# Folding the query and key scales into the rotation tables, and re-ordering the norm and the small loads of a feed-forward layer

## The diff under test

Three things change. The query and key scales are multiplied into the four rotation tables once per layer; in the loop the scale multiply and the half-swapping copy go, and the second table multiply reads its halves swapped. In the feed-forward the small loads are issued ahead of W2, and land in the buffer HG, which is used later for its own purpose. The statistics of chunk c+1 are broadcast before W1 of chunk c, and its HN is normed after W1 of chunk c and ahead of the additions that follow W2 of chunk c. A scratch row (TMPr) is also merged into another (RSr).

```diff
@@ layer_att, ahead of the loop over tiles
+        for tab, qsofs in (("Aq", 0), ("Bq", 0), ("Ak", 512), ("Bk", 512)):
+            E("ve", lambda e, tab=tab, qsofs=qsofs: e.tensor_tensor(
+                rope[:, rp[tab]:rp[tab] + NT * DH].rearrange("p (t n) -> p t n", t=NT),
+                rope[:, rp[tab]:rp[tab] + NT * DH].rearrange("p (t n) -> p t n", t=NT),
+                Aqs[:, qsofs:qsofs + DH].unsqueeze(1).broadcast_to((128, NT, DH)),
+                op=OP.mult),
+              wait=[db_rope])
@@ layer_att, in the loop, for queries and for keys
-                    seg(f16b[:, sl]), pq[:, qsofs:qsofs + 512],
+                    seg(f16a[:, sl]), pq[:, qsofs:qsofs + 512],
                     stat[:, statsl].unsqueeze(2).broadcast_to((128, HEADS, DH)),
                     op=OP.mult))
-                E("ve", lambda e, sl=sl, qsofs=qsofs: e.tensor_tensor(
-                    f16a[:, sl], f16b[:, sl], Aqs[:, qsofs:qsofs + 512], op=OP.mult))
-                E("ve", lambda e, sl=sl: e.tensor_copy(
-                    f16b[:, sl].rearrange("p (h u n) -> p h u n", h=HEADS, u=2),
-                    f16a[:, sl].rearrange("p (h u n) -> p h u n",
-                                          h=HEADS, u=2)[:, :, ::-1, :]))
                 E("ve", lambda e, sl=sl, Atab=Atab, t=t: e.tensor_tensor(
                     seg(f16c[:, sl]), seg(f16a[:, sl]), ropeslice(Atab, t), op=OP.mult))
                 E("ve", lambda e, sl=sl, Btab=Btab, t=t: e.tensor_tensor(
-                    seg(f16b[:, sl]), seg(f16b[:, sl]), ropeslice(Btab, t), op=OP.mult))
+                    f16b[:, sl].rearrange("p (h u n) -> p h u n", h=HEADS, u=2),
+                    f16a[:, sl].rearrange("p (h u n) -> p h u n",
+                                          h=HEADS, u=2)[:, :, ::-1, :],
+                    ropeslice(Btab, t).rearrange("p h (u n) -> p h u n", u=2),
+                    op=OP.mult))
@@ layer_ffn, the loads
-        lgst = self.sb(stF, "lgst" + L, [8, 128])
...
+        lgst = HG[0:8, 0:128]
+        lbst = HG[0:8, 128:256]
+        b1ast = HG[0:22, 256:384]
+        b1gst = HG[0:22, 384:512]
...
-        for pc in range(21):
-            E("ge", lambda e, pc=pc, l=l: e.dma_start(
-                out=W2i[:, 1024 * pc:1024 * (pc + 1)],
...
         ds_done = (ds, C[ds])
+        for pc in range(21):
+            E("ge", lambda e, pc=pc, l=l: e.dma_start(
+                out=W2i[:, 1024 * pc:1024 * (pc + 1)],
...
@@ layer_ffn, the chunks
+        def emit_bc(cn):
             w = [("ve", ve_rows)]
-            if c > 0:
-                w.append(("ve", C["ve"]))
+            if cn == 1:
+                w.append(("ve", ve_bc_evac[0]))
+            elif cn >= 2:
+                w.append(("ve", ve_x3[4 * cn - 6]))
...
             E("ve", lambda e: e.tensor_copy(BCr[:], pB[:]), wait=[("pe", pe_bc)])
+            ve_bc_evac[cn] = C["ve"]
+
+        def emit_hnorm(cn):
             for j in range(DJ):
...
+            ve_hn_by_c[cn] = C["ve"]
+
+        emit_bc(0)
+        emit_hnorm(0)
+        for c in range(4):
+            if c < 3:
+                emit_bc(c + 1)
+            ve_hn = ve_hn_by_c[c]
+            HNc = HN
...
+            if c < 3:
+                emit_hnorm(c + 1)
             for tt in range(4):
                 t = 4 * c + tt
...
+                if tt % 2 == 0 and (c + 1) in ve_bc_evac:
+                    w.append(("ve", ve_bc_evac[c + 1]))
```

More of the change, by code:

```diff
@@ L450, in layer_att @@
         ds_done = (ds, C[ds])
+        rp = {"Aq": 0, "Bq": NT * DH, "Ak": 2 * NT * DH, "Bk": 3 * NT * DH}
         E("ge", lambda e: e.memset(Av[:], 1.0), wait=[("ve", self.xt_ready)])
@@ L471, in layer_att @@
           wait=[("pe", pe_ks)])
+        for tab, qsofs in (("Aq", 0), ("Bq", 0), ("Ak", 512), ("Bk", 512)):
[5 more added lines that the diff above has]
+              wait=[db_rope])
         ve_qs2 = C["ve"]
-        rp = {"Aq": 0, "Bq": NT * DH, "Ak": 2 * NT * DH, "Bk": 3 * NT * DH}
         def ropeslice(tab, t):
@@ L816, in layer_ffn @@
         MUr = self.sb(stF, "MUr" + L, [1, 512], F32)
-        TMPr = self.sb(stF, "TMPr" + L, [1, 512], F32)
         RSr = self.sb(stF, "RSr" + L, [1, 512], F32)
@@ L820, in layer_ffn @@
         BCr = self.sb(stF, "BCr" + L, [128, 1024])
-        lgst = self.sb(stF, "lgst" + L, [8, 128])
-        lbst = self.sb(stF, "lbst" + L, [8, 128])
-        b1ast = self.sb(stF, "b1ast" + L, [22, 128])
-        b1gst = self.sb(stF, "b1gst" + L, [22, 128])
+        lgst = HG[0:8, 0:128]
+        lbst = HG[0:8, 128:256]
+        b1ast = HG[0:22, 256:384]
+        b1gst = HG[0:22, 384:512]
         lgc = self.sb(stF, "lgc" + L, [128, 8], F32)
@@ L841, in layer_ffn @@
         gate_w = [("ve", self.xt_ready)]
-        for pc in range(21):
-            E("ge", lambda e, pc=pc, l=l: e.dma_start(
-                out=W2i[:, 1024 * pc:1024 * (pc + 1)],
[L845 to L850, removed]
         E("ge", lambda e, l=l: e.dma_start(
             out=lgst[:], in_=self.dlg[l].rearrange("(j p) -> j p", p=128)),
-          inc=[(ds, 16)], dma=True)
+          wait=gate_w, inc=[(ds, 16)], dma=True)
         E("ge", lambda e, l=l: e.dma_start(
@@ L873, in layer_ffn @@
         ds_done = (ds, C[ds])
+        for pc in range(21):
+            E("ge", lambda e, pc=pc, l=l: e.dma_start(
+                out=W2i[:, 1024 * pc:1024 * (pc + 1)],
+                in_=self.dw2[l, 128 * pc:128 * (pc + 1), :]),
+              inc=[(d2, 16)], dma=True)
+        E("ge", lambda e, l=l: e.dma_start(
+            out=W2i[0:42, 21 * 1024:22 * 1024], in_=self.dw2[l, 2688:2730, :]),
+          inc=[(d2, 16)], dma=True)
+        d2_done = (d2, C[d2])
         def trsmall(e):
@@ L912, in layer_ffn @@
               wait=[("pe", pe_st)])
-            E("ve", lambda e: e.tensor_tensor(TMPr[:], MUr[:], MUr[:], op=OP.mult))
+            E("ve", lambda e: e.tensor_tensor(RSr[:], MUr[:], MUr[:], op=OP.mult))
             E("ve", lambda e: e.scalar_tensor_tensor(
-                TMPr[:], pR[0:1, 512:1024], 1.0 / D, TMPr[:],
+                RSr[:], pR[0:1, 512:1024], 1.0 / D, RSr[:],
                 op0=OP.mult, op1=OP.subtract))
-            E("ve", lambda e: e.tensor_scalar(TMPr[:], TMPr[:], 1e-5, None, op0=OP.add))
+            E("ve", lambda e: e.tensor_scalar(RSr[:], RSr[:], 1e-5, None, op0=OP.add))
             ve_vr = C["ve"]
-            E("se", lambda e: e.activation(RSr[:], TMPr[:], AF.Ln), wait=[("ve", ve_vr)])
+            E("se", lambda e: e.activation(RSr[:], RSr[:], AF.Ln), wait=[("ve", ve_vr)])
             E("se", lambda e: e.activation(RSr[:], RSr[:], AF.Exp, scale=-0.5))
@@ L939, in layer_ffn, with bc @@
         sub = 0
-        for c in range(4):
+        ve_hn_by_c = {}
+        ve_bc_evac = {}
+        def emit_bc(cn):
             w = [("ve", ve_rows)]
-            if c > 0:
-                w.append(("ve", C["ve"]))
-            def bc(e, c=c):
+            if cn == 1:
+                w.append(("ve", ve_bc_evac[0]))
+            elif cn >= 2:
+                w.append(("ve", ve_x3[4 * cn - 6]))
+            def bc(e, cn=cn):
                 e.matmul(pB[:, 0:512], self.cones[0:1, :],
-                         Frb[0:1, 512 * c:512 * (c + 1)], start=True, stop=True)
+                         Frb[0:1, 512 * cn:512 * (cn + 1)], start=True, stop=True)
                 ins = e.matmul(pB[:, 512:1024], self.cones[0:1, :],
-                               Frb[0:1, 2048 + 512 * c:2048 + 512 * (c + 1)],
+                               Frb[0:1, 2048 + 512 * cn:2048 + 512 * (cn + 1)],
                                start=True, stop=True)
@@ L954, in layer_ffn @@
             E("ve", lambda e: e.tensor_copy(BCr[:], pB[:]), wait=[("pe", pe_bc)])
+            ve_bc_evac[cn] = C["ve"]
+        def emit_hnorm(cn):
             for j in range(DJ):
-                ofs = self.xtcol(j, 512 * c) - (1 if j >= 4 else 0)
+                ofs = self.xtcol(j, 512 * cn) - (1 if j >= 4 else 0)
                 E("ve", lambda e, ofs=ofs: e.tensor_tensor(
-                    self.scr[0][:, 0:512], self.XT[:, ofs:ofs + 512], BCr[:, 0:512],
-                    op=OP.mult))
+                    self.scr[0][:, 0:512], self.XT[:, ofs:ofs + 512],
+                    BCr[:, 0:512], op=OP.mult))
                 E("ve", lambda e: e.tensor_tensor(
-                    self.scr[0][:, 0:512], self.scr[0][:, 0:512], BCr[:, 512:1024],
-                    op=OP.add))
+                    self.scr[0][:, 0:512], self.scr[0][:, 0:512],
+                    BCr[:, 512:1024], op=OP.add))
                 E("ve", lambda e, j=j: e.scalar_tensor_tensor(
-                    HN[:, 512 * j:512 * (j + 1)], self.scr[0][:, 0:512], lgc[:, j:j + 1],
+                    HN[:, 512 * j:512 * (j + 1)], self.scr[0][:, 0:512],
+                    lgc[:, j:j + 1],
                     lbc[:, j:j + 1].broadcast_to((128, 512)), op0=OP.mult, op1=OP.add))
-            ve_hn = C["ve"]
+            ve_hn_by_c[cn] = C["ve"]
[6 more added lines that the diff above has]
```

(5 more changed lines are left out.)

## What the kernel has to compute

```python
def _layer(x, wqkv, qs, ksc, wo, lg, lb, w1, b1, w2, b2):
    h = shift_token(x)
    qkv = h @ wqkv                      # 1024 -> 3 * 512
    q, k, v = jnp.split(qkv, 3, axis=-1)
    q, k, v = (to_heads(q), to_heads(k), to_heads(v))   # 8 heads of 64
    q = l2norm(q) * qs
    k = l2norm(k) * ksc
    q, k = rotary_xpos(q, k)            # q*cos*scale + rotate_half(q)*sin*scale
    o = local_attention(q, k, v)        # windows of 512
    x = x + o @ wo
    h = shift_token(x)
    mu = h.mean(-1, keepdims=True)
    var = h.var(-1, keepdims=True)
    h = (h - mu) / jnp.sqrt(var + 1e-05) * lg + lb
    h = h @ w1 + b1                     # 1024 -> 2 * 2730
    a, g = jnp.split(h, 2, axis=-1)
    h = a * jax.nn.gelu(g, approximate=False)
    x = x + h @ w2 + b2                 # 2730 -> 1024
    return x
```

## Baseline

| | |
|---|---|
| median of 4 runs | 4716.03 us (4656.29 to 4767.86) |
| the profiled execution | 4634.28 us |
| its span, slowest core | 4632.7 us |
| TensorE matmuls (PE) | 2815.5 us busy, 61% of the span |
| VectorE (DVE) | 1540.0 us, 33% |
| ScalarE (ACT) | 567.8 us, 12% |
| GpSimd (POOL) | 507.7 us, 11% |
| chain that ended last | PE 53%, DVE 24%, issue 8%, DMA 7%, ACT 5%, POOL 3% |

### One profiled run, no edit

The page is one execution under the profiler, slowest core; times in us unless marked ns, Lnnn a source line. Parts: engine busy times, 40 slices in busy tenths (PEclk is TensorE's granted clock), DMA queues, the critical chain, the costliest instruction groups (busy, mean ns, idle before and its releaser), DMA issues.

```text
span 4632.7 us, 36031 instructions; the slowest of 8 cores (4601.9 to 4632.7 us)
## 1 busy us (share of the span) xinstructions
PE 2815.5 (61%) x10925; PEld 1068.7 (23%) x11068; DVE 1540.0 (33%) x2372; ACT 567.8 (12%) x890; POOL 507.7 (11%) x917
## 2 busy tenths in 40 slices
PE   2655655333787876267887633487878428777920
PEld 1212221111222222023333311122222103333310
DVE  2763333344323233122122244422232312222144
ACT  0011111010121211110010010011111021100101
POOL 3000000000000000222342100000000114223200
PEclk9877776666555556579998766655555759889965
DMA  6000000100000000544664200000000146445411
GB/s 103 10 3 7 9 9 19 27 0 0 1 1 1 0 0 10 85 59 56 80 95 59 41 0 0 0 1 0 1 1 0 25 69 94 62 62 74 61 59 50
DMA packets 137384, 143.20 MB, mean 31 GB/s; under 512 B 33436, under 2 KB 115356, under 8 KB 137200
## 3 DMA queue, kind: packets, MB, share of 16 engines
q0 software_dynamic: 127840, 121.71, 18.9%
q1 hardware_dynamic: 9360, 19.17, 1.1%
HBM read 249.90 MB, written 12.58 MB: 57 GB/s over the span
## 4 chain that ended last, share of the span: by engine, by line
PE 53%; DVE 24%; issue 8%; DMA 7%; ACT 5%; POOL 3%; DVEq 1%; ACTq 0%; SPq 0%; POOLq 0%
PE pA L993 5%; PE pQKV L492 5%; PE pG L998 5%; PE pP L277 5%; PE pX3a L1045 4%; PE pX3b L1045 3%; PE pAV L685 3%; DMA W1g<-w_i 3%; DVE g2f L298 2%; PE pST L705 1%; PE pST L702 1%; DVE XT L163 1%; PE pS L705 1%; PE pS L702 1%; PE pWo L782 1%
## 5 line engine op out<-in xcount | busy, mean ns | idle before, releaser
L993 PE MATMUL pA<-HN,W1a 128*128 128x512 bf16 (+1 forms) x1380 | 357.7, 403 | 194.6 <-DVE HN L963 136.6
L998 PE MATMUL pG<-HN,W1g 128*128 128x512 bf16 (+1 forms) x1382 | 338.9, 386 | 1.7 <-issue 0.4
L975 POOL DMA_DIRECT2D W1a<-w_i x384 | 234.0, 609 | 877.9 <-PE pG L998 870.5
L1017 DVE SCALAR_TENSOR_TENSOR HG<-pA,b1ac,scr 128x512 bf16<-128x512 f32 (+1 forms) x176 | 132.1, 750 | 590.4 <-ACT scr L1012 590.4
L560 PE MATMUL pT<-k_cI,f16c 128*128 128x128 f16 x128 | 18.7, 300 | 388.3 <-DVE f16c L553 388.3
L747 DVE CAST Arbc<-pS 64x512 bf16<-64x512 f32 x32 | 21.8, 682 | 696.5 <-PE pS L742 696.5
L979 POOL DMA_DIRECT2D W1g<-w_i x384 | 236.9, 617 | 34.9 <-issue 34.8
L1012 ACT ACTIVATE scr<-pG,b1gc 128x512 bf16<-128x512 f32 (+1 forms) x176 | 120.9, 687 | 960.2 <-PE pG L998 810.5
L993 PEld LDWEIGHTS pA<-HN,W1a 128*128 128x128 bf16 (+1 forms) x1408 | 140.8, 102 | 383.5 <-issue 238.5
L492 PE MATMUL pQKV<-AQ,XT 128*128 128x512 bf16 x748 | 222.6, 464 | 5.5 <-DVE Aqs L470 3.2
L765 POOL DMA_DIRECT2D AO<-wo_i x8 | 4.3, 561 | 1938.6 <-DVE AoT L750 1938.6
(11 more groups left out here) (238 smaller groups left out, 3722.5 us busy)
## 6 DMA issues: line engine op xcount, KB each, us to landing
W1a<-w_i POOLq DMA_DIRECT2D x320, 128.0 KB, 6.9
W1g<-w_i POOLq DMA_DIRECT2D x320, 128.0 KB, 7.2
W2i<-w_i POOLq DMA_DIRECT2D x42, 256.0 KB, 16.8
out<-of_sb SPq DMA_DIRECT2D x16, 512.0 KB, 2.6
wst<-Wqkv POOLq DMA_DIRECT2D x24, 256.0 KB, 4.0
AQ<-wqkv_i POOLq DMA_DIRECT2D x16, 384.0 KB, 12.8
XS<-x POOLq DMA_DIRECT2D x16, 256.0 KB, 15.0
x1h<-XS SPq DMA_DIRECT2D x16, 256.0 KB, 2.0
```

Source lines behind the costliest of these rows:

```text
L975: E("ge", lambda e, j=j, b5=b5, wa=wa, l=l, bb=bb: e.dma_start(out=W1a[bb][:, 512 * j:512 * j + wa], in_=self.dw1[l, 128 * j:128 * (j + 1) ...
L993: ins = e.matmul(pA[pp][0:wh, :], W1a[bb][:, 512 * j + 128 * i5:512 * j + 128 * i5 + wh], HN[:, 512 * j:512 * (j + 1)], start=(j == 0), st ...
L998: ins = e.matmul(pG[pp][0:wh, :], W1g[bb][:, 512 * j + 128 * i5:512 * j + 128 * i5 + wh], HN[:, 512 * j:512 * (j + 1)], start=(j == 0), st ...
L1017: E("ve", lambda e, wh=wh, pc=pcglob, pp=pp: e.scalar_tensor_tensor(HG[0:wh, 512 * pc:512 * (pc + 1)], pA[pp][0:wh, :], b1ac[0:wh, pc:pc + ...
```

## On the chip

Faster: a run takes 4.9% less time than it did.

The changed kernel takes 4429.48 us (median of 7 runs, 4418.69 to 4470.61); the kernel before 4692.25 us (median of 10, the four runs above among them). Some executions of either kernel are in a slower state of the chip, and the ratios, and the median spans of the eight cores given from here on (means over a kernel's runs), leave these out. The ratio is 0.9508, 95% interval 0.9445 to 0.9571, so 4.9% faster, about 231 us (0.0492 x 4692). The median span of the eight cores fell from 4612.6 to 4396.6 us, by 216. The profiled execution took 4435.19 us.

The account below looks back on a forecast made before the run. The prediction held that TensorE is not the limit where the change acts but waits there. Its terms summed as 52 + 120 + 66 = 238 us, about 5%; it gave 4455 us, range 4380 to 4540, without showing the subtraction.

Parts of the forecast that it names:

- The norm of the next chunk, behind W2: Feed-forward: six of eight 17 us waits for HN go behind the second product, 102 us, with some 3 more each: 120.
- the step: Feed-forward: VectorE's 15 us of norming fit beside two output tiles of 46 matmuls, 20 us.
- The small loads ahead of W2: Feed-forward: the wait for the last small bias load shrinks by 33 us per layer, 66 in all.
- The estimate of 9 us for the new wait: Feed-forward small loads: with the queue empty they take 9 us in all, where one wait was 43.5 us.
- The rotation: Query/key stage: multiply and copy removed per tile and half save 59 us, table multiplies return 7: net 52.
- The step that failed: Query/key stage: 0.9 us per tile and half, 64 in all, is all on the path: 59 us.
- The table multiplies: Ahead of the query/key loop: four of 1,024 columns per layer, about 0.9 us each, cost 7 us back.
- The feared rival: Feed-forward: the 120 and 66 turn into waits for W1, only 52 remains, about 4664 us; within 2%: chance 0.05.

Follow-up runs that it names:

- three further kernels with the early norm: The changed kernel with W2 issued first again (4466.36 us), with 40 extra matmuls per token tile (4349.37 us), or with the old rotation and 48 extra (4461.51 us).
- The fill of 48 with the old rotation: The changed kernel with the old scale multiply and half-swapping copy back, no table multiplies, and 48 extra matmuls per token tile in TensorE's wait: 4461.51 us, ratio 0.9622.

## Review

### Why the prediction was right, and which term was mis-sized

The forecast was 4455 us in a range of 4380 to 4540, and a gain of 238 us made of three terms. Measured were 4429.48 us and a gain of about 231 us by the ratio, 216 by the median span of the eight cores. The 4455 us do not follow from the sum: 4716.03 us, the time before that was known then, less 238 is 4478. That 4455 lies nearer is luck; the terms are judged by the gain. The main cause, stated outright: TensorE's idle time at the head of six feed-forward chunks is gone, which is 122 of the 217 us that the terms below give. With the statistics' broadcast and the norm put back at the head of their chunk, and all else of the change kept, the median span of the eight cores rose by 123 us (4396.6 to 4519.9), TensorE waited 137.0 us for the norm instead of 29.0, and the W1 and W2 stage was back from about 520 to 581 and 585 us per layer.

- **The norm of the next chunk, behind W2: forecast 120 us.** Right. The W1 and W2 stage fell from 586 us to 519 to 530 per layer, 122 us for both in the profiled execution and 132 by the level of 520 that the other kernels show. VectorE's norm did fit beside the first W2 tiles, as the step said: W1 starts 0.5 us behind W2's last matmuls, with the two broadcasts between, where 18.9 us had passed.
- **The small loads ahead of W2: forecast 66 us.** Right. The wait for the last of them fell from 84.6 to 19.0 us for both layers, and the way from the output product to the first small transpose from 44 and 42 us to 11 and 11, 64 us for both. With W2 issued first again it went back to 43 and 41 us, and the median span of the eight cores rose by 48 us, of which this way has 62; 7 us came back in W1 and W2 of one layer. The estimate of 9 us for the new wait was the measured one (9.7 at most), and the statistics behind it kept their 102 us.
- **The rotation: forecast 52 us, about 31 came.** The step that failed is that the 0.9 us saved per tile and half are "all on the path, so 59 us": it put at nothing what the change does to the matmuls behind the wait. The wait for the rotated tile did fall by 58 us (388.3 to 330.0), and the swapped read did cost the old 425 ns. But the stage fell by only 18 us per layer, 36 for both. The projection that TensorE runs between two waits grew from 6.87 to 7.46 us (core 2, layer 0), with the granted clock in its stretches at 0.66 more often and at 0.83 less; over the eight cores it grew by 0.5 us in layer 0 and 0.7 in layer 1. The engine idles 10.3 us per tile where it idled 12.1, and came back slower. The table multiplies came in as a wait of 8.6 us for both layers, where a wait of 3.2 us had stood, so about 5 us went back (7 were forecast).
- **That the clock does this, and not some other work between two tiles, was shown by filling the wait.** With 40 matmuls per tile placed into it, which change nothing on VectorE, the projection took 6.02 us, the stage fell to 276 and 278 us, and the kernel to 4349.37 us. The Trainium skill, "TensorE: Matmul & The Clock Gate", section "HAM oscillation", tells that idle gaps between bursts of matmuls bring the array back to its lower clock, so that each burst pays again; the trace agrees, with 0.65 to 0.83 granted in projections behind a wait, and 1.00 in most behind the fill.
- **The feared rival, that TensorE would wait for W1 instead, did not come.** The wait for W1 has a mean of 45.2 us over the cores before the change and 52.4 after it; with the norm at the head it is 41.7, and in three further kernels with the early norm 42.0 to 44.1. It varies between cores and executions (32 to 74 us), and not with the norm's place.

What stays open is why the clock is lower on average behind a wait of 10.3 us than behind one of 12.1 us. The wait's length is not all: behind the same 12.0 us one projection of the kernel before reached 2.4 GHz after 2.2 us, and another after 5.5. Lengths between and beyond the two were not tried.

### What to carry to other kernels

Price a change by the wait it ends, stage by stage, and then look at what the engine does right after the wait: here the waits were read off to a few us, and the one large error lay in the matmuls behind them. Work that one engine does while the other waits can go beside the other's next long product, if the buffer is free by then (HN is, once W1 of its chunk is done). Small loads that a long chain starts from belong ahead of the large loads in the same queue where the large ones are needed later, as W2 is here.

### What the runs showed of the hardware that was not expected

A shorter wait can come with slower matmuls behind it: with 10.3 instead of 12.1 us of idle time per tile the same 24 matmuls took 7.46 instead of 6.87 us. Matmuls whose product is thrown away made the kernel faster (ratio 0.9385 against 0.9508, 28 us per layer in their stage), by keeping up the granted clock of the matmuls behind them.

The fill of 48 with the old rotation did not: the projections behind it ran at 0.80 of the clock. On cores 0 and 1 alone the granted clock stood at a third level, 0.81, from 872 to 1033 us, and a matmul of 512 columns took 0.2625 us, between the 0.216 of full speed (1.73 us for eight) and twice that at half speed. The feed-forward of the changed kernel, on all eight cores at once, does not show it: its granted clock is 0.95 and 0.97 over the two layers on core 4, and eight matmuls take 1.73 us. In the two filled kernels it came up in the feed-forward too, for a time and on two cores alone: 0.81 from 2020 to 2180 us on cores 0 and 1 of the one with the old rotation, and for some 100 us of the second layer on cores 2 and 3 of the other.
